# Turning half of a pair's ctx one step earlier, GpSimd in pieces of 512 columns, and new instruction orders

## The diff under test

The first batch's two tiles of ctx of the next pair are copied, subtracted and turned in the step ahead (for the first pair, in the opening part). Their target may be written once the first batch of the present pair has left its products with the values, so the wait counts half of the groups less. GpSimd's scaling and addition go in pieces of 512 columns, all scalings of a pair of tiles ahead of the additions, and the addition of the first batch stands ahead of the pair's last mask. TensorE, ScalarE and VectorE have many other pieces in a new order; what is computed stays the same. The core of the diff:

```diff
-POOL_B_STEPS = PAIR
+POOL_B_STEPS = PAIR * HALVES
...
# SyncE
             def turn_ctx(q, t):
-                if t == 0 and (not isinstance(q, int) or q > 0):
-                    sp.wait_ge(att_full, q * GROUPS)
+                if t % HALVES == 0 and (not isinstance(q, int) or q > 0):
+                    sp.wait_ge(att_full, q * GROUPS - (GROUPS // 2 if t == 0 else 0))
                     set_apart(sp, sp_passed)
...
             def step(q):
                 a, ahead, f = stages(q)
-                for t in range(TILES):
+                for t in range(HALVES, TILES):
                     turn_ctx(q, t)
...
                 if a:
+                    for t in range(HALVES):
+                        turn_ctx(q + 1, t)
                     sp.wait_ge(att_full, q * GROUPS + GROUPS)
                     load_ctx(q + 1, 1)
...
# TensorE, one of many places
-                b_scores(q, 0, 2, xb)
-                if a:
                     a_product(q + 1, 3, 2, 3, xb)
                 b_values(q, 0, 0, xb)
+                b_scores(q, 0, 2, xb)
...
# ScalarE
-                b_half_ctx(q, 0)
-                b_half_ctx(q, 1)
+                if a:
+                    a_exp_diff(q + 1, 0)
+                if f:
+                    rstd2_of(q - 1, 0, steps_f)
                 if a:
                     a_exp(q + 1, 1, 0)
...
                 b_half_ctx(q, 2)
                 b_half_ctx(q, 3)
...
+                b_decay(q, 1, 2)
+                if a:
+                    b_half_ctx(q + 1, 0)
...
                     f_rstd3(q - 1, steps_f)
+                if a:
+                    b_half_ctx(q + 1, 1)
                 b_decay(q, 1, 3)
...
# VectorE
-                b_half_ctx(q, 0)
...
-                b_half_ctx(q, 1)
...
                 b_weights(q, 1, 4, xb)
+                if a:
+                    b_half_ctx(q + 1, 0)
+                if f:
+                    f_shift3(q - 1)
                 b_weights(q, 1, 5, xb)
...
                 b_head_norm(q, 0, steps_b)
                 if a:
+                    b_half_ctx(q + 1, 1)
                     a_norm(q + 1, 0, xb)
...
# GpSimd
             def b_add(q, b):
...
+                scaled = q * POOL_B_STEPS + HALVES * b
+                for j in range(HALVES):
+                    G.tensor_tensor(hn[:, j, :], hn[:, j, :], normw_bc[:, 0, :], ALU.mult).then_inc(pool_b, 1)
+                for j in range(HALVES):
+                    pool.wait_ge(pool_b, scaled + (j + 1))
+                    if j == 0 and b == 1:
+                        pool.wait_ge(x1_kept, q + 1)
+                    to = x2[:, 2 * b + j, :]
+                    was = x1[:, j, :] if b == 0 else to
+                    last = G.tensor_tensor(to, hn[:, j, :], was, ALU.add)
+                last.then_inc(y_ready, 1)
...
                 b_mask(q, 1, 2)
+                b_add(q, 0)
                 b_mask(q, 1, 3)
-                b_add(q, 0)
```

More of the change, by code:

```diff
@@ L524, in begin @@
                 load_x_in_when(2, 2 * CH)
+                for t in range(HALVES):
+                    turn_ctx(0, t)
             def end(q):
-                for t in range(TILES):
+                for t in range(HALVES, TILES):
                     turn_ctx(q, t)
@@ L919, in step @@
                 if a:
+                    a_product(q + 1, 1, 1, 0, xb)
                     a_product(q + 1, 1, 0, 0, xb)
@@ L923, in step @@
                     a_product(q + 1, 1, 0, 3, xb)
-                    a_product(q + 1, 1, 1, 0, xb)
+                    a_product(q + 1, 1, 1, 1, xb)
                     a_product(q + 1, 1, 2, 0, xb)
+                    a_product(q + 1, 1, 2, 1, xb)
+                    a_product(q + 1, 1, 1, 2, xb)
                 b_turn_x1(q, 0, xb)
                 if a:
-                    a_product(q + 1, 1, 1, 1, xb)
-                    a_product(q + 1, 1, 2, 1, xb)
-                    a_product(q + 1, 1, 1, 2, xb)
+                    a_product(q + 1, 1, 1, 3, xb)
                 b_turn_x1(q, 1, xb)
@@ L950, in step @@
                 if a:
+                    a_product(q + 1, 2, 1, 3, xb)
                     a_product(q + 1, 2, 2, 0, xb)
@@ L955, in step @@
                     a_product(q + 1, 2, 2, 2, xb)
-                    a_product(q + 1, 2, 2, 3, xb)
+                    a_product(q + 1, 3, 0, 0, xb)
                 b_cumulate(q)
                 if a:
-                    a_product(q + 1, 3, 0, 0, xb)
+                    a_product(q + 1, 2, 2, 3, xb)
                 if f:
@@ L971, in step @@
                 if a:
+                    a_product(q + 1, 3, 0, 1, xb)
                     a_product(q + 1, 3, 0, 2, xb)
@@ L982, in step @@
                 if a:
-                    a_product(q + 1, 3, 1, 1, xb)
+                    a_product(q + 1, 3, 0, 3, xb)
                 b_max_back(q)
                 if a:
+                    a_product(q + 1, 3, 1, 1, xb)
                     a_product(q + 1, 3, 1, 2, xb)
-                    a_product(q + 1, 3, 1, 3, xb)
                 b_spread_max(q, 0, 0)
                 if a:
-                    a_product(q + 1, 3, 0, 3, xb)
+                    a_product(q + 1, 3, 1, 3, xb)
                 b_scores(q, 0, 0, xb)
@@ L998, in step @@
                     f_last(q - 1, 0, 3, xb)
+                b_spread_max(q, 0, 2)
+                if f:
                     f_last(q - 1, 1, 0, xb)
-                b_spread_max(q, 0, 2)
+                    f_last(q - 1, 1, 1, xb)
+                    f_last(q - 1, 1, 2, xb)
+                    f_last(q - 1, 1, 3, xb)
                 if a:
                     a_product(q + 1, 3, 2, 0, xb)
+                b_scores(q, 0, 1, xb)
+                if a:
                     a_product(q + 1, 3, 2, 1, xb)
[L1004 to L1009, removed]
+                b_spread_max(q, 0, 3)
                 if a:
                     a_product(q + 1, 3, 2, 2, xb)
-                b_spread_max(q, 0, 3)
-                b_scores(q, 0, 2, xb)
-                if a:
                     a_product(q + 1, 3, 2, 3, xb)
                 b_values(q, 0, 0, xb)
+                b_scores(q, 0, 2, xb)
                 b_values(q, 0, 1, xb)
@@ L1025, in step @@
                 b_values(q, 0, 7, xb)
+                b_spread_max(q, 1, 1)
                 b_scores(q, 1, 0, xb)
-                b_spread_max(q, 1, 1)
                 if f:
@@ L1032, in step @@
                     f_last(q - 1, 2, 3, xb)
+                b_spread_max(q, 1, 2)
+                if f:
+                    f_last(q - 1, 3, 0, xb)
                 b_scores(q, 1, 1, xb)
                 if f:
-                    f_last(q - 1, 3, 0, xb)
                     f_last(q - 1, 3, 1, xb)
-                b_spread_max(q, 1, 2)
+                if turn:
+                    a_product(q + 2, 0, 0, 0, xb)
                 if f:
                     f_last(q - 1, 3, 2, xb)
+                if turn:
+                    a_product(q + 2, 0, 0, 1, xb)
+                if f:
                     f_last(q - 1, 3, 3, xb)
                 if turn:
-                    a_product(q + 2, 0, 0, 0, xb)
-                    a_product(q + 2, 0, 0, 1, xb)
-                    a_product(q + 2, 0, 2, 0, xb)
[L1045 to L1049, removed]
+                    a_product(q + 2, 0, 1, 0, xb)
+                b_spread_max(q, 1, 3)
+                b_scores(q, 1, 2, xb)
+                if turn:
+                    a_product(q + 2, 0, 0, 2, xb)
+                    a_product(q + 2, 0, 1, 1, xb)
+                    a_product(q + 2, 0, 0, 3, xb)
+                b_values(q, 1, 0, xb)
+                if a:
+                    a_turn_hidden(q + 1, 0, xb)
+                    a_turn_hidden(q + 1, 1, xb)
+                if turn:
+                    a_product(q + 2, 0, 1, 2, xb)
+                    a_product(q + 2, 0, 2, 0, xb)
+                    a_product(q + 2, 0, 1, 3, xb)
+                b_values(q, 1, 1, xb)
+                if a:
+                    a_turn_hidden(q + 1, 2, xb)
                 if turn:
@@ L1052, in step @@
                     a_product(q + 2, 0, 2, 2, xb)
-                    a_product(q + 2, 0, 0, 3, xb)
+                b_values(q, 1, 2, xb)
                 if a:
[L1055 to L1062, removed]
+                    a_turn_hidden(q + 1, 3, xb)
                 if turn:
                     a_product(q + 2, 0, 2, 3, xb)
[L1065 to L1069, removed]
                 b_values(q, 1, 3, xb)
@@ L1129, in end @@
                 f_last(q - 1, 3, 3, xb)
+                b_spread_max(q, 1, 3)
                 b_scores(q, 1, 2, xb)
-                b_spread_max(q, 1, 3)
                 b_values(q, 1, 0, xb)
@@ L1440, in begin @@
                 a_apply(0)
+                b_half_ctx(0, 0)
+                b_half_ctx(0, 1)
             def step(q):
@@ L1454, in step @@
                 if a:
-                    a_soft(q + 1, 1, 0)
+                    a_exp(q + 1, 1, 0)
                 b_half_ctx(q, 2)
                 b_half_ctx(q, 3)
```

(124 more changed lines are left out.)

65 lines of the change are left out of this document (17 added, 48 removed).

## The program it belongs to

```python
def reference(x, ctx_1024, ...):
    x = _layernorm(x + _L0_attn_ref(x, W_f, b_f, W_i, b_i, W_h, b_h))
    x = _layernorm(x + _L0_xattn_ref(x, ctx_1024, ctx_1024, igate_w, igate_b, fgate_w, fgate_b, norm_w))
    x = _layernorm(x + _L0_ffn_ref(x, W, b, lora_down, lora_up, down_aux, up_aux))
    return x

def _L0_xattn_ref(q, k, v, ...):              # 8 heads of 64
    gate_in = jnp.concatenate([q, k, v], axis=-1)
    ig = jnp.transpose(gate_in @ igate_w.T + igate_b, (0, 2, 1))
    fg = jnp.transpose(gate_in @ fgate_w.T + fgate_b, (0, 2, 1))
    log_f_cum = jnp.cumsum(jax.nn.log_sigmoid(fg), axis=-1)
    log_fg_mat = log_f_cum[:, :, :, None] - log_f_cum[:, :, None, :]
    log_D = jnp.where(ltr, log_fg_mat + ig[:, :, None, :], -jnp.inf)
    max_log_D = jnp.max(log_D, axis=-1, keepdims=True)
    D = jnp.exp(log_D - max_log_D)
    C = jnp.einsum('bhsd,bhtd->bhst', qh, kh) / jnp.sqrt(jnp.float32(dh)) * D
    normalizer = jnp.maximum(jnp.abs(jnp.sum(C, axis=-1, keepdims=True)), jnp.exp(-max_log_D))
    h = jnp.einsum('bhst,bhtd->bhsd', C / (normalizer + EPS_BACKEND), vh)
    h_norm = (h - mean(h)) / jnp.sqrt(var(h) + EPS_NORM) * norm_w
```

## Where the time went without the edit

| | |
|---|---|
| median of 3 runs | 1240.02 us (1238.94 to 1243.91) |
| profiled execution | 1241.16 us, span 1239.4 us |
| busy: TensorE / VectorE / ScalarE / GpSimd | 1158.2 / 1062.4 / 1034.5 / 379.5 us |
| share of the span | 93% / 86% / 83% / 31% |
| mean granted TensorE clock | 0.974 |
| chain that ended last, by engine | PE 41%, DVE 24%, SPq 10%, issue 10%, ACT 6% |
| largest line of that chain | SPq L439 (the DMA transposes), 10% |

### One profiled run, no edit

The page is one execution under the profiler, slowest core; times in us unless marked ns, Lnnn a source line. Parts: engine busy times, 40 slices in busy tenths (PEclk is TensorE's granted clock), DMA queues, the critical chain, the costliest instruction groups (busy, mean ns, idle before and its releaser), DMA issues.

```text
span 1239.4 us, 25469 instructions
## 1 busy us (share of the span) xinstructions
PE 1158.2 (93%) x7920; PEld 705.1 (57%) x7920; DVE 1062.4 (86%) x2865; ACT 1034.5 (83%) x2200; POOL 379.5 (31%) x434
## 2 busy tenths in 40 slices
PE   7989899999999999999999999999999999998585
PEld 4345556555665755565565655566565556656362
DVE  4667889899898989899898989989898999978664
ACT  5876798989989898998889898988989899886464
POOL 1132333234223323332333323332332332233130
PEclk9999999999999999999999999999999999997697
DMA  7240323433142343414133342314234341310301
GB/s 251 56 91 14 92 67 85 120 83 97 49 124 56 85 118 85 118 34 127 51 98 96 85 118 63 109 52 123 59 85 118 85 118 32 87 52 18 86 1 68
DMA packets 196066, 104.00 MB, mean 84 GB/s; under 512 B 136388, under 2 KB 169156, under 8 KB 196027
## 3 DMA queue, kind: packets, MB, share of 16 engines
q1 hardware_dynamic: 194442, 103.51, 31.1%
q10 hardware_dynamic: 1584, 0.01, 0.1%
HBM read 55.24 MB, written 16.78 MB: 58 GB/s over the span
## 4 chain that ended last, share of the span: by engine, by line
PE 41%; DVE 24%; SPq 10%; issue 10%; ACT 6%; DMA 3%; POOL 1%; DVEq 1%; ACTq 0%; POOLq 0%
SPq L439 10%; PE bank L652 5%; PE bank L654 5%; PE bank L653 5%; DVE x_res L1774 3%; PE bank L818 3%; PE bank L820 2%; PE bank L819 2%; DMA ctxT_lo<-half_lo 2%; PE bank L773 2%; PE bank L775 2%; PE bank L774 2%; DVE wts L1856 2%; PE bank L785 2%; DVE hn L1907 2%
## 5 line engine op out<-in xcount | busy, mean ns | idle before, releaser
L652 PE MATMUL bank<-xT_hi,w_hi 128*128 128x512 f16 x768 | 292.8, 381 | 10.6 <-DVE splus L1750 5.9
L654 PE MATMUL bank<-xT_hi,w_lo 128*128 128x512 f16 x768 | 291.9, 380 | 0.0
L653 PE MATMUL bank<-xT_lo,w_hi 128*128 128x512 f16 x768 | 291.7, 380 | 0.0
L2308 POOL TENSOR_SCALAR_AFFINE_SELECT dec<-dec 128x256 f32<-128x256 f32 x256 | 122.9, 503 | 460.4 <-ACT dec L1279 460.4
L1856 DVE SCALAR_TENSOR_TENSOR wts<-bank,dec 128x384 f32<-128x384 f32 x256 | 134.3, 547 | 34.7 <-PE bank L754 26.4
L1277 ACT ACTIVATE dec<-bank,a_tok 128x256 f32<-128x256 f32 x256 | 122.7, 479 | 22.1 <-PE bank L738 21.6
L2324 POOL TENSOR_TENSOR hn<-hn,normw_bc 128x1024 f32<-128x1024 f32 x31 | 73.9, 2384 | 218.6 <-DVE hn L1909 218.6
L652 PEld LDWEIGHTS bank<-xT_hi,w_hi 128*128 128x128 f16 x768 | 78.1, 102 | 91.3 <-DVE splus L1750 17.7
L1219 ACT ACTIVATE soft<-soft 128x512 f32<-128x512 f32 x192 | 120.6, 629 | 9.1 <-DVE soft L1729 4.9
L654 PEld LDWEIGHTS bank<-xT_hi,w_lo 128*128 128x128 f16 x768 | 75.1, 98 | 91.5 <-issue 1.1
L2297 POOL TENSOR_TENSOR fgate<-splus 128x512 f32<-128x512 f32 x64 | 81.8, 1277 | 141.9 <-DVE splus L1750 132.0
(11 more groups left out here) (188 smaller groups left out, 2755.8 us busy)
## 6 DMA issues: line engine op xcount, KB each, us to landing
x_in<-in_x_dram SPq DMA_DIRECT2D x16, 1024.0 KB, 6.8
x_res<-in_x_dram SPq DMA_DIRECT2D x16, 1024.0 KB, 5.2
ctx_v<-in_ctx_dram SPq DMA_DIRECT2D x64, 256.0 KB, 3.3
out_dram<-y SPq DMA_DIRECT2D x15, 1024.0 KB, 5.6
x<-in_L_attn_W_f_dram SPq DMA_DIRECT2D x1, 1024.0 KB, 6.0
y<-in_L_attn_W_i_dram SPq DMA_DIRECT2D x1, 1024.0 KB, 11.0
hid<-in_L_attn_W_h_dram SPq DMA_DIRECT2D x1, 1024.0 KB, 13.2
y<-in_L_ffn_W_dram SPq DMA_DIRECT2D x1, 1024.0 KB, 12.5
```

The lines of the kernel that those rows point to most:

```text
L652: pe.matmul(to[:, :], hi, xT_hi[:, part, :], start=(part == 0), stop=False)
L653: pe.matmul(to[:, :], hi, xT_lo[:, part, :], start=False, stop=False)
L654: mm = pe.matmul(to[:, :], lo, xT_hi[:, part, :], start=False, stop=(part == CH - 1))
L2308: last = G.affine_select(out=diag, in_=diag, compare_op=ALU.is_ge, fill=0.0, base=0, pattern=[[0, 2], [1, P]], channel_multiplier=-1)
```

## Forecast, written ahead of the run

The prediction took TensorE, VectorE and ScalarE to share the limit (391.55, 366 and 358 us busy in 400). Its sum was 1240 - 14 (TensorE's waits) - 4 (last step) = 1222 us, range 1202 to 1244.

## Timing with the edit

Change in run time: -1.5%.

The changed kernel takes 1223.38 us (median of 4 runs, 1221.83 to 1223.89) against 1240.96 us before: ratio 0.9854, 95% interval 0.9831 to 0.9877. The profiled execution has a span of 1221.8 us. Lines of the kernel shift by 4 to 9: L672 is now L676, L681 is L685, L2308 is L2316, L2324 is L2333.

What follows compares the result with a forecast made beforehand.

Steps and rivals of the forecast that it cites:

- TensorE has only some 21 us to give, and 14 us of it will come: Inner steps: TensorE idles about 21 us over some 14 steps; most of 10.1 and part of 16.7 us waiting saved, 14 us.
- The chain loses 5.5 us in each step: Head of each step: four of eight ctx transposes move a step ahead, shortening the chain about 5.5 us per step.
- The new orders count for nothing, GpSimd's pieces are unpriced: Whole kernel: new orders cut both ways, counted as nothing; GpSimd's halves carry the same elements and got no price.
- About 4 us come straight off the last step: Last step: nothing fills TensorE there, so about 4 us of the chain's 5.5 come off the end.
- GpSimd's late mask makes it slower (the rival): Pair's last mask, after hn: VectorE's last two products wait 1.5 us in 15 steps, no gain, 1262 us; slower chance 0.18.

## Review

### Why the total of the prediction was right and its reasons only in part

**The main cause.** Before, two things ended last together at the gate products of every step: the last transpose of ctx, issued by 16.36 us after x1 is begun, and the last x1T_lo (the lo part of the turned x1, a subtraction on VectorE), done at 16.69. Early turning takes the first to 13.08. It also takes two subtractions from VectorE ahead of x1T_lo, which can then be done at 15.9, if VectorE's clip of 512 columns in front of it is not held up by a pass of GpSimd: with the old orders and GpSimd's pieces it came at 15.95 in a step with a clip of 0.48 us, and at 16.98 in those with a clip of 1.52 us. The new orders and GpSimd's pieces see to that (clip 0.42 us, x1T_lo at 15.87) and carry the gain through to the next step. So the gates come 1.90 us earlier, the first exponentials 1.45, and a step is 1.41 us shorter in the mean of the twelve inner steps (852.61 to 835.66 us, 16.95 of the 17.6 us gained). With the turning undone and all orders new x1T_lo stayed at 16.73 and the kernel took 1241.53 us, as before; with the turning and GpSimd's part but the old orders it took 1250.6 us. Neither half gains; together they gave 0.9854 of the time.

**TensorE has only some 21 us to give, and 14 us of it will come.** Right in kind. Its idle time over the twelve inner steps fell from 17.13 to 5.42 us, 11.7 us, and 5.24 us more came out of its modelled busy time, presumably of gaps that the modelled ends had hidden. The 14 us were taken from totals of the whole run, most of 10.1 us of waiting for the turned ctx and a part of 16.7 us for the bank turning x1. Only 4.4 and 7.2 us of these lay in the inner steps, and they fell to 0 and 1.3 us, 10.3 us together. That the inner steps gave 16.95 us, near the 14, is in part luck.

**The chain loses 5.5 us in each step.** Over-sized. The turned ctx came 3.3 us earlier, since the transposes at the head start later now (7.9 against 4.9 us after x1 is begun: they turn the tiles that are loaded last); x1T_lo, next in line, came 0.82 us earlier, and the gates gained 1.90 us.

**The new orders count for nothing, GpSimd's pieces are unpriced.** This step failed. Without the new orders the early turning loses: alone it took 1285.77 us, some of that through a lower granted clock (0.952 in the mean against 0.974). There VectorE's clip of 512 columns stood behind GpSimd's pass of 1024 columns (2.58 instead of 0.42 us), and with it x1T_lo. With GpSimd's pieces added, 1250.6 us. Taking GpSimd's part out of the changed kernel gave 1230.79 us, and taking out TensorE's order alone 1259.65 us. The new orders also account for most of what the last but one step lost: from the beginning of its x1 to that of the next it took 73.27 us before, 68.86 in the changed kernel and 69.56 with the turning undone, but 72.92 with the turning, GpSimd's pieces and the old orders. The prediction priced the early turning as a gain that stands by itself; the trace before showed 0.67 us for each subtraction and a clip of 0.95 us instead of 0.42, so both costs could have been asked about.

**About 4 us come straight off the last step.** This failed too: the last step went from 88.48 to 89.15 us. Its first transpose of the kernel before and its last:

```profile
1152.17 2.11 SPq L439 DMA_TRANSPOSE ctxT_hi<-half_hi  x1
...
1163.07 1.27 SPq L439 DMA_TRANSPOSE ctxT_lo<-half_lo  x1
```

After:

```profile
1139.28 1.22 SPq L439 DMA_TRANSPOSE ctxT_hi<-half_hi  x1
...
1143.15 1.27 SPq L439 DMA_TRANSPOSE ctxT_lo<-half_lo  x1
```

From the store that opens the step (1150.92 before, 1132.65 after) to the end of the last transpose it was 13.4 us and is 11.8 us: half as many transposes, but the first of them starts 6.6 instead of 1.3 us after the store, because the new order of the last step has VectorE do the norm of the heads ahead of these tiles' subtractions. And x1T_lo, done 12.1 us after the store before, is now done at 14.9: the new order puts VectorE's statistics, which wait 2.4 us for GpSimd's addition, ahead of the last two of its four subtractions. The gates' copy began 16.8 us after the store and now 16.1, and the rest of the step gave it back. What the sum had here came elsewhere: the last but one step lost 4.33 us and the opening gained 3.01, neither of which was forecast. So the total of 1222 us was met (1223.38) by terms of which only the inner steps' came out near its size, and that the errors cancel is luck.

**GpSimd's late mask makes it slower (the rival).** VectorE's last two products were to wait 1.5 us for it in each step. They did not: with GpSimd's part alone the ratio was 1.001 (0.9999 to 1.0022), and VectorE's wait for masked tiles was 8.0 us before and 6.9 us after. What grew is VectorE's wait for GpSimd's sums, from 0.8 to 12.3 us.

**Left open.** Which places of the new orders matter is not settled: TensorE's order without the others took 1314.33 us, the others without TensorE's 1259.65 us. ScalarE's and VectorE's new orders were not tried apart. That the old orders lose the gain to the two subtractions ahead of the norm was tried by putting them behind it; that took 1278.77 us, moved other things too, and does not settle it. The opening is 3 us longer, nearly all of it in its first step: from the beginning of its x1 to that of the next it took 77.06 us before and 80.01 after, 79.46 with the turning undone, and 78.35 with the turning and GpSimd's pieces but the old orders. So most of it seems to come with the new orders; which of them was not followed up.

### What to carry to other kernels

Where two inputs of one product arrive within half a microsecond of each other, moving one ahead helps only as far as the other comes ahead too; look for both before pricing either. Here the turned ctx came 3.3 us earlier and the gates 1.90. With in-order engines that are 83 to 95% busy, moved work has a price at its new place, so a move and the orders around it are one change and must be timed as one: here each half alone was worth nothing or less. And a GpSimd pass may hold up a VectorE instruction such as the clip for as long as the pass lasts. Cutting the pass into pieces bounds that wait, and it cost little here: the scalings of hn kept GpSimd, 32% busy, for 87.3 us instead of 73.9.

### What the runs showed of the hardware

A clip of 512 f32 columns on VectorE took 0.42 us when no GpSimd pass held it up, 2.58 us when it came just behind the start of GpSimd's pass of 1024 columns (2.35 us), and 1.52 us just behind the start of one of 512 columns (1.27 us). Each clip that was held up ended 0.28 or 0.29 us after the end of the pass, in the kernel before too (0.95 us).

With the early turning alone, TensorE stood the same 2.1 us at the head of the steps looked at, but its granted clock afterwards differed. Where it stayed at 1.00 the step took 72.9 us. Where it was at the lower level (1.2 GHz) for some 3 us the step took 74.6 us, and for some 10 us (0.52 from 538 to 548 us) 77.9 us. So a stall of 2 us turned into 5 us more, or into nothing more. Each microsecond at the lower level cost about half a microsecond (5.0 us for 10).
